# Score products of two heads on half the array's rows each, side by side

**Profiler page.** How to read it: one execution, slowest core, us unless ns; L and a number is a source line. 1 busy time by engine, 2 the same in 40 slices (tenths; PEclk the granted TensorE clock), 3 DMA queues, 4 the chain that set the end, 5 groups by cost and what they waited for, 6 DMA issues and landing times. The chain is left out here.

```text
span 421.1 us, 7588 instructions; the slowest of 8 cores (416.2 to 421.1 us)
## 1 busy us (share of the span) xinstructions
PE 379.0 (90%) x1854; PEld 183.7 (44%) x1854; DVE 287.0 (68%) x455; ACT 235.8 (56%) x423; POOL 182.5 (43%) x271
## 2 busy tenths in 40 slices
PE   6889979887898787999688999999999999989896
PEld 2433424332343335578444443454334344228566
DVE  3599978999999984237877887667767766102235
ACT  3366695666455534364574356658665855871270
POOL 4336765888999850013284226020252302061000
PEclk9788887878888888799987888888888888889999
DMA  5610000000000000000035613300000000000000
GB/s 105 134 2 1 2 1 0 1 2 1 0 0 3 0 0 0 2 1 2 10 102 162 182 37 120 111 2 2 1 2 2 2 2 2 2 2 2 1 2 13
DMA packets 15465, 10.68 MB, mean 25 GB/s; under 512 B 6633, under 2 KB 12385, under 8 KB 15424
## 3 DMA queue, kind: packets, MB, share of 16 engines
q1 hardware_dynamic: 14880, 10.06, 9.2%
q10 hardware_dynamic: 544, 0.14, 0.1%
HBM read 7.08 MB, written 2.59 MB: 23 GB/s over the span
## 5 line engine op out<-in xcount | busy, mean ns | idle before, releaser
L1650 DVE TENSOR_REDUCE att_top<-ps 128x2 f32<-128x1024 f32 (+2 forms) x72 | 86.6, 1223 | 30.9 <-PE ps L1777 19.4
L1583 ACT ACTIVATE shared<-ps 128x512 f32<-128x512 f32 (+2 forms) x160 | 80.6, 556 | 40.5 <-PE ps L1845 39.6
L312 POOL TENSOR_TENSOR shared<-shared,ssm_c_rows 128x512 f32<-128x512 f32 x64 | 80.3, 1269 | 9.1 <-DVE shared L547 4.4
L664 PE MATMUL ps<-shared,ident 128*128 128x512 f32 x128 | 74.2, 715 | 0.0
L1845 PE MATMUL ps<-q_stack,k_stack 128*128 128x512 bf16 (+3 forms) x192 | 54.7, 369 | 1.0 <-ACT shared L1583 0.8
L1777 PE MATMUL ps<-k_stack,q_stack 128*128 128x512 bf16 (+2 forms) x224 | 50.3, 344 | 1.0 <-DVE k_stack L1636 1.0
L1860 PE MATMUL ps<-shared,att_v_group 128*32 128x512 f32 (+3 forms) x384 | 46.8, 570 | 1.2 <-POOL shared L1489 1.2
L371 ACT ACTIVATE ps<-shared,ssm_neg_a 128x512 f32<-128x512 f32 x64 | 43.2, 691 | 8.1 <-DVE shared L547 7.8
L1489 POOL TENSOR_SCALAR_AFFINE_SELECT shared<-shared 128x512 f32<-128x512 f32 x32 | 20.1, 635 | 62.7 <-ACT shared L1583 62.7
L377 ACT ACTIVATE ssm_c_rows<-ps 128x512 f32<-128x512 f32 x32 | 19.1, 597 | 39.5 <-PE ps L645 39.3
L547 DVE TENSOR_TENSOR_SCAN shared<-ps,ssm_carry,ssm_dbx 128x512 f32<-128x512 f32 x32 | 39.3, 1270 | 2.8 <-DVE ssm_dbx L533 2.8
(11 more groups left out here) (285 smaller groups left out, 501.0 us busy)
## 6 DMA issues: line engine op xcount, KB each, us to landing
stack_rows<-parts_then_experts SPq DMA_DIRECT2D x12, 192.0 KB
q_stack<-stack_rows SPq DMA_DIRECT2D x6, 200.0 KB
k_stack<-stack_rows SPq DMA_DIRECT2D x6, 200.0 KB
parts_then_experts<-in_L_ffn_W SPq DMA_DIRECT2D x2, 512.0 KB
parts_then_experts<-in_L_ffn_w SPq DMA_DIRECT2D x1, 1024.0 KB
x_sb<-in_L_attn_resid SPq DMA_DIRECT2D x2, 256.0 KB, 4.5
att_v_next<-att_xl SPq DMA_DIRECT2D x1, 508.0 KB
ssm_w_in_w<-in_L_attn_in_w ACTq DMA_DIRECT2D x1, 128.0 KB, 3.7
```

The lines of the kernel that those rows point to most:

```text
L312: nc.gpsimd.tensor_tensor(v, v, c_rows[:, g % BUFS, :], ALU.mult).then_inc(s_hc, 1)
L664: nc.tensor.matmul(y_bank[e], ident[:, :], h[:, g % BUFS, e, :], start=g % N_STATE == 0, stop=g % N_STATE == N_STATE - 1).then_inc(s_red, 1)
L1583: nc.scalar.activation(to, keys_by_pair(k), ACT.Exp, scale=SCALE).then_inc(s_p, 1)
L1650: nc.vector.tensor_reduce(to, scores, AX.X, ALU.max).then_inc(s_max, 1)
```

**Starting point.**

| | us |
|---|---|
| time, median of 3 runs | 423.63 (420.91 to 424.2) |
| time of the profiled execution | 422.63 |
| its span, slowest core (core 5) | 421.1 |
| spans of the 8 cores | 416.2 to 421.1 |
| TensorE (PE) busy, core 5 | 379.0 (90%) |
| VectorE (DVE) busy | 287.0 (68%) |
| ScalarE (ACT) busy | 235.8 (56%) |
| GpSimd (POOL) busy | 182.5 (43%) |

**Task.**

```
q, k, v = heads(x @ w_attn.T + b_attn), heads(x)
scores = einsum('bhqd,bhkd->bhqk', q, k) * scale          # causal
y_ar   = softmax(scores) @ v
e      = v[:, :, 1:] - y_ar[:, :, :-1]
qa, ka = -leaky_relu(-q2 * scale), sigmoid(k2 * scale * 0.02)
ma     = tril(einsum('bhqd,bhkd->bhqk', qa, ka))          # no softmax
y_ma   = ma @ e
out    = y_ar @ w_proj.T + b_proj + (y_ma @ w_proj.T + b_proj)
```

**Modification.** Each score product takes only the rows of its head's half of the array (`rows_of(jp)`: rows 0 to 49 or 64 to 113). The second products are issued for two heads one after the other, into two banks, and wait until both banks are free. The product without softmax takes the 32 rows of its group instead of masked keys, two units at a time over three banks; the masked keys and the reduction behind them go. The planner gets other durations and other `HOLD` values, and steps of two exponentials and two such units. The query stack keeps its zeros.

```diff
-    LATENCY, MA_FIRST, AT_ONCE = 0.25, 6, 0.05
-    SCORES, AT_A_TIME = 0.46, 1.0
-    HOLD = {"maximum": 0.0, "exponential": 0.0, "values": 0.02, "transpose_top": -0.02, "transpose_y": -0.21, "ma_scores": 0.43, "z": 0.59}
+    LATENCY, MA_FIRST, AT_ONCE, CLOCK, SWITCH = 0.25, 4, 0, 0.85, 0.06
+    HOLD = {'maximum': 0.1, 'exponential': -0.23, 'values': 0.22, 'transpose_top': -0.11, 'transpose_y': 0.01, 'ma_scores': 0.8, 'z': 0.29}
+    products = lambda n: n / 2400 / CLOCK + SWITCH
...
+    def rows_of(jp):
+
+        return slice(HEAD_AT * jp, HEAD_AT * jp + STACK_ROWS)
...
-        pool.wait_ge(s_ka, 2)
-        nc.gpsimd.tensor_tensor(ka_groups[:, :, :], kaT_own[:, :].unsqueeze(1).broadcast_to([P, GROUPS, OWN]),
-                                group_of[:, :].unsqueeze(2).broadcast_to([P, GROUPS, OWN]), ALU.mult).then_inc(s_qa_heads, 1)
...
                 for jp in range(2):
-                    m = nc.tensor.matmul(out[:, jp, at, :], qst[:, g, 2 * pp + jp, qt * P:(qt + 1) * P], kst[:, g, pp, k0:k0 + n],
+                    rows = rows_of(jp)
+                    m = nc.tensor.matmul(out[:, jp, at, :], qst[rows, g, 2 * pp + jp, qt * P:(qt + 1) * P], kst[rows, g, pp, k0:k0 + n],
                                          start=n > P and at == 0, stop=last and not mask_last)
...
-            if k >= T_BANKS:
-                pe.wait_ge(s_p, k - T_BANKS + 1)
-            out = keys_by_pair(k)
+            if k + 1 >= T_BANKS:
+                pe.wait_ge(s_p, k + 1 - T_BANKS + 1)
             for at, pp in enumerate(pairs):
-                i = nc.tensor.matmul(out[:, at, :], kst[:, g, pp, kb * P:(kb + 1) * P],
-                                     qst[:, g, 2 * pp + jp, half * CH + lo:(half + 1) * CH], start=at == 0, stop=at == len(pairs) - 1)
-            i.then_inc(s_t, 1)
+                for jp in range(2):
+                    i = nc.tensor.matmul(keys_by_pair(k + jp)[:, at, :], kst[rows_of(jp), g, pp, kb * P:(kb + 1) * P],
+                                         qst[rows_of(jp), g, 2 * pp + jp, half * CH + lo:(half + 1) * CH], start=at == 0, stop=at == len(pairs) - 1)
+                    if at == len(pairs) - 1:
+                        i.then_inc(s_t, 1)
...
-            if n >= 2:
-                pe.wait_ge(s_m_sb, n - 1)
-            nc.tensor.matmul(t_bank[n % 2], ka_groups[:, g, i * P:(i + 1) * P], qa_heads[:, :, i * P:(i + 1) * P],
+            if n == T_BANKS - 1:
+                pe.wait_ge(s_kb, 2)
+            if n >= T_BANKS:
+                pe.wait_ge(s_m_sb, n - T_BANKS + 1)
+            nc.tensor.matmul(t_bank[n % T_BANKS], kaT_own[rows, i * P:(i + 1) * P], qa_heads[rows, :, i * P:(i + 1) * P],
                              start=True, stop=True).then_inc(s_m, 1)
```

More of the change, by code:

```diff
@@ L1115, with ma_units @@
 MA_UNITS = [(i, g) for i in range(OT) for g in range(GROUPS)]
+MA_AT_ONCE = 2
+MA_STEPS = len(MA_UNITS) // MA_AT_ONCE
+def ma_units(n):
+    return range(n * MA_AT_ONCE, (n + 1) * MA_AT_ONCE)
 FIRST_ITEMS = len(ITEMS_OF[UNITS_OF[0][1]])
 def softmax_order():
-    LATENCY, MA_FIRST, AT_ONCE = 0.25, 6, 0.05
-    SCORES, AT_A_TIME = 0.46, 1.0
-    HOLD = {"maximum": 0.0, "exponential": 0.0, "values": 0.02, "transpose_top": -0.02, "transpose_y": -0.21, "ma_scores": 0.43, "z": 0.59}
+    LATENCY, MA_FIRST, AT_ONCE, CLOCK, SWITCH = 0.25, 4, 0, 0.85, 0.06
+    HOLD = {'maximum': 0.1, 'exponential': -0.23, 'values': 0.22, 'transpose_top': -0.11, 'transpose_y': 0.01, 'ma_scores': 0.8, 'z': 0.29}
+    products = lambda n: n / 2400 / CLOCK + SWITCH
     order = [("maximum", s) for s in range(FIRST_ITEMS)]
@@ L1153, in softmax_order @@
             can.append((max(tensor, banks_free), vector, "maximum"))
-        if k < n_exp and next_ma == len(MA_UNITS) and QUADS[EXP_ITEMS[k][0]][0] in top_ready and len(quad_end) > EXP_ITEMS[k][0] - PV_BUFS:
-            free = exp_end[k - T_BANKS] + LATENCY if k >= T_BANKS else 0.0
+        if k < n_exp and next_ma == MA_STEPS and QUADS[EXP_ITEMS[k][0]][0] in top_ready and len(quad_end) > EXP_ITEMS[k][0] - PV_BUFS:
+            free = exp_end[k + 1 - T_BANKS] + LATENCY if k + 1 >= T_BANKS else 0.0
             can.append((max(tensor, free, top_ready[QUADS[EXP_ITEMS[k][0]][0]]), scalar, "exponential"))
@@ L1168, in softmax_order @@
             can.append((max(tensor, y_out[next_y] + LATENCY, banks_free), 0.0, "transpose_y"))
-        if next_ma < len(MA_UNITS) and s >= MA_FIRST + next_ma // 2:
+        if next_ma < MA_STEPS and s >= MA_FIRST + next_ma:
             can.append((tensor, -1.0, "ma_scores"))
@@ L1177, in softmax_order @@
             masked = len(segments) * P if diagonal_of(s) else 0
-            tensor = start + SCORES + (2 * masked / 2400 + 0.04 if masked else 0.0) + 0.04 * (len(segments) - 1)
+            tensor = start + products(BANK) + (products(2 * masked) if masked else 0.0) + 0.04 * (len(segments) - 1)
             vector = max(vector, tensor + LATENCY) + 1.22
@@ L1191, in softmax_order @@
             order.append((kind, k))
[L1192 to L1195, removed]
+            tensor = start + products(columns(k))
+            for _ in range(2):
+                scalar = max(scalar, tensor + LATENCY) + exp_cost(k)
+                exp_end.append(scalar)
+                k += 1
             if k == FIRST_EXP[quad + 1] and quad in DIAGONALS:
@@ L1201, in softmax_order @@
             order.append((kind, q))
-            tensor = start + 4 * (CH - QUADS[q][2]) / 2400 + 0.1
+            tensor = start + products(4 * (CH - QUADS[q][2]))
             quad_end.append(tensor)
@@ L1211, in softmax_order @@
             order.append((kind, next_top))
-            tensor = start + 0.55
+            tensor = start + 0.45 / CLOCK + SWITCH
             scalar = max(scalar, tensor + LATENCY) + 1.02
@@ L1229, in softmax_order @@
             order.append((kind, next_ma))
-            tensor = start + 0.88
-            scalar = max(scalar, tensor + LATENCY) + 0.58
+            tensor = start + products(4 * BANK)
+            scalar = max(scalar, tensor + LATENCY) + 0.58 * MA_AT_ONCE
             next_ma += 1
@@ L1268, in attention @@
     qa_heads = sb("qa_heads", [P, GH, OWN])
-    head_of, group_of = sb("head_of", [P, GH]), sb("group_of", [P, GROUPS])
-    ka_groups = sb("ka_groups", [P, GROUPS, OWN])
+    head_of = sb("head_of", [P, GH])
     ma = sb("ma", [P, OT, GROUPS, GH, P])
@@ L1503, in _ @@
             elif kind == "ma_scores":
-                select_ma(n)
+                for unit in ma_units(n):
+                    select_ma(unit)
             elif kind == "select":
@@ L1588, in copy_ma @@
             act.wait_ge(s_m, n + 1)
-            nc.scalar.activation(flat(ma[:, i, g, :, :]), t_bank[n % 2], ACT.Copy).then_inc(s_m_sb, 1)
+            nc.scalar.activation(flat(ma[:, i, g, :, :]), t_bank[n % T_BANKS], ACT.Copy).then_inc(s_m_sb, 1)
         for kind, n in ORDER:
             if kind == "ma_scores":
-                copy_ma(n)
+                for unit in ma_units(n):
+                    copy_ma(unit)
             elif kind == "transpose_top":
@@ L1597, in _ @@
                 exponential(n)
+                exponential(n + 1)
             elif kind == "sums_out":
@@ L1614, in _ @@
         step.mark(nc.vector.tensor_reduce(head_of[:, :], heads_apart, AX.X, ALU.max))
-        step.mark(nc.vector.tensor_reduce(group_of[:, :], heads_apart.rearrange("p j g -> p g j"), AX.X, ALU.max))
         def rests(n):
@@ L1833, in scores_transposed @@
         def scores_transposed(k):
-            q, jp, pairs = EXP_ITEMS[k]
+            q, _, pairs = EXP_ITEMS[k]
             u, kb, lo = QUADS[q]
@@ L1865, in ma_scores @@
             i, g = MA_UNITS[n]
+            rows = group_cols(g)
             if n == 0:
-                pe.wait_ge(s_qa_heads, 2)
+                pe.wait_ge(s_qa_heads, 1)
+                pe.wait_ge(s_ka, 2)
                 pe.wait_ge(s_kb, 1)
                 pe.wait_ge(s_rows_sb[1], 2 * PAIRS)
-            if n >= 2:
-                pe.wait_ge(s_m_sb, n - 1)
-            nc.tensor.matmul(t_bank[n % 2], ka_groups[:, g, i * P:(i + 1) * P], qa_heads[:, :, i * P:(i + 1) * P],
+            if n == T_BANKS - 1:
[3 more added lines that the diff above has]
+            nc.tensor.matmul(t_bank[n % T_BANKS], kaT_own[rows, i * P:(i + 1) * P], qa_heads[rows, :, i * P:(i + 1) * P],
                              start=True, stop=True).then_inc(s_m, 1)
@@ L1920, in _ @@
             elif kind == "ma_scores":
-                ma_scores(n)
+                for unit in ma_units(n):
+                    ma_scores(unit)
             elif kind == "state":
```

**Predicted.** The prediction took TensorE to bound the attention; with about 34 us of its work gone and gaps added, 136 us would become about 113, so 423.6 minus 22 gives about 402 us, 8 times in 10 between 392 and 413.

**After the run.** New time over old: 1.0201, so slower.

The kernel after takes 432.52 us (median, 430.14 to 433.52) against 423.62 us before: the ratio is 1.0201, with a 95% interval of 1.0155 to 1.0247. It is slower, by about 2%. In the profiled executions the slowest core's span goes from 421.1 to 428.5 us.

The account below looks back on a forecast made before the run.

Parts of the forecast that it names:

- TensorE bounds the attention: From 245 to 357 us TensorE was taken as the limit, busy 111.8 of 112 us at clock 0.81.
- Two heads on different rows run at once: In the score products, assumed from columns seen running at once; half of about 78 us of streaming goes, 39 us.
- About 34 us of TensorE work go: Up to 357 us: 39 us from score products, about 4 from the product without softmax, less about 8 taken back.
- The stagger: Between score products of a pair, 0.04 to 0.05 us per pair, about 8 us taken back from the gain.
- Gaps of about a tenth, 136 us become about 113: Over 245 to 381 us, fixed order and bank waits leave gaps of about a tenth of the time.
- The two-bank wait: At 80 pairs of second products, waiting for banks lets ScalarE run dry, about 0.1 us each; part of the slower case.
- 22 us forecast: The whole kernel's expected gain, subtracted from 423.6 us to give about 402 us.
- The tail after 357 us gains little, since ScalarE sets it: From 357 to 381 us, after the maxima, little gain: ScalarE is busy 18.7 of 24 us, nearly as tight.
- The strongest way to the other side: Products on different rows do not overlap and pairwise bank waits starve ScalarE: about 431 us; slower by over 1% had 0.07.

**Why the prediction was wrong.**

The prediction was 402 us, 392 to 413, with 0.87 on faster; the kernel went to 432.5 us from 423.6.

**Main cause.** Two changes came together, and the one that costs outweighs the one that gains. The second products of two heads are issued as one step, in a new order, and need two of the three banks free, while ScalarE works only from those three. With all products left on 128 rows, this order and its pairs alone took the kernel to 433.4 us, from 420.7 us that before took on that chip. With the old order and single waits, the half rows alone took it from 420.7 to 415.6 us. The sum of the two is 7.6 us, and 8.9 us were measured. In the loop, the time from the first maximum to the last exponential, the order costs about 11 us and the rows give 8 to 10, on cores at 0.81 but for falls. Against the forecast the larger miss is another: of 34 us of TensorE's work that were to go, 10 went.

Pairs cost in both plans that were tried: before's plan merged into pairs, with half and 32 rows, took 161 to 166 us of loop at a clock of 0.81, the change itself 161 to 163. In before's plan the wait for banks is the cause: with half rows, putting only the wait for two banks into it took the kernel from 415.6 to 433.6 us (on another chip, where before took 420.3 us), and TensorE's waits for exponentials from 2.3 to 18.0 us on one core. Falls of the clock came with it, 20 us in that core's loop instead of 3, and may be part of that loss. In the new plan those waits are 7.5 us, and with each product waiting for its own bank cores at equal clock took 425 to 428 us, no less than the change's 424 to 425. So for the new plan it is shown that order and pairs cost, but not by which wait.

**"TensorE bounds the attention."** Right for the kernel before: it was busy 111.8 of 112 us.

**"Two heads on different rows run at once."** Right, though the trace before showed it for columns only. A pair of 512 columns takes 0.44 us where it took 0.70. The Trainium skill says the same in TensorE: Matmul & The Clock Gate, section Part 3: Packing small matmuls: products on different row groups run concurrently. The trace agrees, with 0.44 us for two.

**"About 34 us of TensorE work go."** This is the step that failed most. In the loop TensorE was busy for 155.5 us before and for 145.5 us after: 10 us went. Three things stand against the other 24; their sizes are estimates in part and add up to about 30 us.

- The clock was held at 0.81 in the sum. In the slowest core it fell to 0.5, the level of 1.2 GHz, for 17 and 10 us between 236 and 271 us and for 20 us from 366 us on. With all products on 128 rows and the same order, only 3 to 7 us were at 0.5 in these places. So the half-row and 32-row products bring the falls in this kernel. What one costs is seen in the kernel in which each product of a pair waits for its own bank: two cores of one execution differ by the last fall of the loop alone, 20 us at 0.5 instead of 1.0, and their loops by 7 us. In the changed kernel TensorE was busy for about 40 us at 0.5 in the loop, which at 0.81 would have been up to 15 us less, an estimate from the ratio of the two levels.
- Changes of tile shape were left out, 0.10 us each. There were 88 in the loop before, all around the values, and 179 after, now also around masks and transposes: 9 us more, an estimate from these counts. The Trainium skill, TensorEngine Tiling (Array Packing), section Key Properties, says that changing the tiling mode drains the engine; the traces agree, 0.36 against 0.27 us and 0.24 against 0.13 us.
- State products that stood behind the loop now stand in it, 6.7 us of TensorE.

The stagger, for which 8 us were taken back, was sized too high: the next pair starts after 0.27 us, the time of one product, so nearly nothing is lost between pairs.

**"Gaps of about a tenth, 136 us become about 113."** The gaps came out about as forecast, the total did not. TensorE's idle time in the loop rose from 4.3 to 17.7 us; the forecast had about 13 us of gaps on 100 us of work. With 10 us less work and 13 us more idle time the loop became 3.4 us longer, and not 23 us shorter. The two-bank wait was priced separately, at 0.1 us for each of 80 pairs, 8 us, and only for the case in which rows do not overlap. The order cost 11 us of loop whether the rows were halved or not. With half rows in the old order, without that wait, the loop became 8 to 10 us shorter and the kernel 1.2% faster (415.6 us). Even that is less than half of the 22 us forecast.

**"The tail after 357 us gains little, since ScalarE sets it."** It gained nothing, for another reason: from 366 to 385 us, with the clock at 0.5, TensorE was busy for 18.2 of 19 us and ScalarE for 8.4. What follows the loop became 3.2 us longer on top (43.5 instead of 40.3 us) in the slowest core, with 8.5 us at 0.5 where before there were none but in the last 2 us.

**"The strongest way to the other side", 431 us.** That the time was nearly right is luck: it rested on products that do not overlap, and they did. Its other half, an 8 us loss by pairwise waits, is near in size to what the order costs. At 0.07, slower had far too little weight.

**What to carry to other kernels.**

When work waits for two banks at a time in a small ring, count the ring in pairs: three banks hold one and a half, and while a pair waits for its two banks the consumer has one bank of work left. In before's order that wait alone cost 18 us. Take the faster products first with the old order and waits; here that alone was a gain of 1.2%, and the rest of the change took back more. Work removed from TensorE is worth less than its time at the old clock if the new tile shapes alternate with old ones, or the clock falls; here the two lines of score products were busy for 37 us less, and the engine's busy time in the loop fell by only 10 us.

**What the runs showed of the hardware.**

- Changing the tile shape costs about 0.10 us: 0.27 us from pair to pair, 0.36 us from a pair to products on 32 columns.
- The granted clock fell to 0.5 with TensorE nearly fully busy: in before's plan merged into pairs, with the 32-row products, it was 0.50 from 227 to 248 us at 18.1 of 21 us busy; with 128-row products without softmax it was 1.00 there at 17.2 of 21 us. The kernel with the lower busy time kept the higher level.
- One fall to 0.5 for 20 us at the end of the loop made the loop 7 us longer, 151.1 against 144.0 us, between two cores of one execution that were alike up to it.
- Fillers of zeros did not raise it in the first stretch (0.52 at 30.2 of 31 us busy), while in the tail the same core had 0.99 with them. What made the difference stays open.
